# Last body of a fused Mamba and MLP layer: output steps made chunk by chunk, and all L products on VectorE

**Profile.** How to read it: one execution, slowest core, us unless ns; L and a number is a source line. 1 busy time by engine, 2 the same in 40 slices (tenths; PEclk the granted TensorE clock), 3 DMA queues, 4 the chain that set the end, 5 groups by cost and what they waited for, 6 DMA issues and landing times.

```text
span 942.2 us, 14331 instructions
## 1 busy us (share of the span) xinstructions
PE 823.2 (87%) x5257; PEld 563.4 (60%) x5257; DVE 673.5 (71%) x999; ACT 562.4 (60%) x1052; POOL 390.7 (41%) x329
## 2 busy tenths in 40 slices
PE   1989848999889997999889998999889997999775
PEld 1468624568556774568556775668556774568334
DVE  6268518886698748886689748886698748876555
ACT  1474237763867557763867447763867557763672
POOL 4052808522555038422565027522555038422342
PEclk9999959999999999999999999999999999999788
DMA  4343010030200320030200320030200310030100
GB/s 143 146 146 52 1 30 1 8 49 6 68 1 8 54 67 2 9 48 6 68 1 9 54 67 1 8 48 6 68 1 8 54 46 1 8 50 6 45 1 23
DMA packets 29590, 33.41 MB, mean 35 GB/s; under 512 B 7376, under 2 KB 24272, under 8 KB 29136
## 3 DMA queue, kind: packets, MB, share of 16 engines
q1 hardware_dynamic: 29520, 32.50, 14.6%
HBM read 23.81 MB, written 8.68 MB: 34 GB/s over the span
## 4 chain that ended last, share of the span: by engine, by line
PE 59%; DVE 25%; ACT 5%; issue 5%; POOL 4%; SPq 2%; DMA 1%; DVEq 0%; POOLq 0%; ACTq 0%
PE ps L552 24%; PE ps L560 14%; DVE acc L1076 8%; DVE lm L382 6%; PE ps L598 5%; PE ps L579 4%; PE ps L734 3%; PE ps L512 2%; PE ps L742 2%; ACT lm L897 2%; DVE inter L1099 1%; ACT lm L899 1%; PE ps L606 1%; DVE xnt_l L1087 1%; DVE res L1178 1%
## 5 line engine op out<-in xcount | busy, mean ns | idle before, releaser
L897 ACT ACTIVATE lm<-ps 128x512 f32<-128x512 f32 x256 | 152.0, 594 | 151.7 <-PE ps L579 150.9
L382 DVE TENSOR_TENSOR lm<-lm,gm 128x512 f32<-128x512 f32 x200 | 168.1, 843 | 71.0 <-ACT lm L899 70.9
L899 ACT ACTIVATE lm<-lm 128x512 f32<-128x512 f32 x256 | 161.6, 631 | 8.0
L1076 DVE SCALAR_TENSOR_TENSOR acc<-pre,cw,acc 128x512 f32<-128x512 f32 x144 | 158.1, 1098 | 8.1 <-ACT halo L852 8.0
L598 PE MATMUL ps<-lm,xpad 128*32 128x128 f32 x2048 | 109.9, 290 | 37.9 <-DVE y L1064 19.2
L382 POOL TENSOR_TENSOR lm<-lm,gm 128x512 f32<-128x512 f32 x56 | 75.8, 1354 | 137.9 <-ACT lm L899 137.9
L560 PE MATMUL ps<-wdn,inter 128*128 128x256 f32 x512 | 122.9, 383 | 0.0
L579 PE MATMUL ps<-segr,segl 128*128 128x512 bf16 x256 | 99.6, 395 | 23.5 <-DMA segr<-a_parts 16.0
L598 PEld LDWEIGHTS ps<-lm,xpad 128*32 128x32 f32 x2048 | 41.7, 109 | 126.8 <-issue 80.7
L811 ACT ACTIVATE th<-ps 128x512 f32<-128x512 f32 x96 | 57.1, 595 | 96.3 <-PE ps L552 94.6
L552 PE MATMUL ps<-xnt_h,wgu_h 128*128 128x512 f32 x256 | 111.5, 435 | 1.9 <-DVE wgu_l L1047 1.5
(11 more groups left out here) (170 smaller groups left out, 1451.2 us busy)
## 6 DMA issues: line engine op xcount, KB each, us to landing
e_sb<-e_rows SPq DMA_DIRECT2D x64, 128.0 KB, 5.2
xin<-in_hidden_states SPq DMA_DIRECT2D x16, 256.0 KB, 4.0
res<-in_hidden_states SPq DMA_DIRECT2D x16, 256.0 KB, 3.1
out<-res SPq DMA_DIRECT2D x16, 256.0 KB, 2.3
spline_w<-wv SPq DMA_DIRECT2D x3, 1032.0 KB, 4.9
segl<-a_parts SPq DMA_DIRECT2D x96, 8.0 KB
segr<-a_parts SPq DMA_DIRECT2D x96, 8.0 KB
raw_in<-in_in_proj_w SPq DMA_DIRECT2D x1, 1376.0 KB, 6.5
```

The lines of the kernel that those rows point to most:

```text
L382: return eng.tensor_tensor(slot, slot, gm[:, k // G, :].unsqueeze(1).broadcast_to([P, 4, P]), ALU.mult)
L897: nc.scalar.activation(slot, pseg[k % 2][:], ACT.Relu).then_inc(sm["seg_read"], 1)
L899: nc.scalar.activation(slot, slot, ACT.Exp, scale=-1.0).then_inc(sm["l_ready"], 1)
L1076: ins = V.scalar_tensor_tensor(a, pre[:, j % 2, :, k:k + ST_B], cw[:, j, k:k + 1], a, ALU.mult, ALU.add)
```

**Timings so far.**

| what | value |
|---|---|
| time, median of 3 executions | 941.44 us (940.93 to 946.51) |
| the profiled execution, own time | 943.97 us |
| its span in the trace | 942.2 us |
| busy share of the span: PE, DVE, ACT, POOL | 87%, 71%, 60%, 41% |
| mean granted TensorE clock | 0.971 of full speed |
| stretch of the last body in the trace | 872.6 to 942.2 us |

**Computes.**

```python
A_cum = jnp.cumsum(Ad, axis=-1)
L = jnp.exp(_segment_sum(Ad))
G = jnp.einsum('bclhn,bcshn->bclsh', Cm, Bm)
M = G * jnp.transpose(L, (0, 2, 3, 4, 1))            # the "L products"
Y_diag = jnp.einsum('bclsh,bcshp->bclhp', M, xdt)
...
Y_off = jnp.einsum('bclhn,bchpn->bclhp', Cm, states) * jnp.transpose(state_decay, (0, 2, 3, 1))[..., None]
y = (Y_diag + Y_off).reshape(b, nc * CHUNK, HEADS, HEAD_DIM) + D_res     # skip term
y = y[:, :s].reshape(b, s, INTER)
y = y * jax.nn.silu(gate)                                                # gate
var = jnp.mean(y * y, axis=-1, keepdims=True)
y = y * jax.lax.rsqrt(var + EPS) * norm_w                                # norm
return y @ out_proj_w.T                                                  # output projection
...
x = x + _L0_attn_ref(xn, ...) + _L0_ffn_ref(xn, ...)                     # residual
```

**Modification.** In the last body (`r = NST - 1`, with `A` false) GpSimd makes no L products: `pool_m` is empty there, and VectorE makes all 32. The tail of that body is gone. In its place each chunk has its own skip term and gate (`gate_last`), squares (`square_last`), output projection into two other PSUM banks and sum of squares over features by four accumulated matmuls (`out_last`), copy of the sum (`sum_last`), root (`scale_last`), and scale and residual (`add_last`). The steps of chunk `q - 1` stand in fixed slots of chunk `q`; those of the last chunk follow the loop. The store waits for three and then four finished chunks.

```diff
...
-def m_by_dve(k):
-
-    return sum(i not in POOL_M for i in range(k + 1))
+def pool_m(r):
+    return POOL_M if r < NST - 1 else ()
+def m_by_dve(r, k):
+    before = r * sum(i not in POOL_M for i in range(NQ * G))
+    return before + sum(i not in pool_m(r) for i in range(k + 1))
+def block_of(q):
+    return cols(q).start // P
...
         o_psum y_off s_psum s_decayed s_ready y_sum
-        y_gated sq_ready sqs_ready ss_psum ss_ready rms_ready evac_done po_free
+        y_gated sq_ready sqs_ready fin_done ss_psum ss_ready rms_ready evac_done po_free
         act_step dve_step pool_step""".split()
...
         HB = ST_B // P
+        po_last = [psum[2][:].rearrange("p (t h) -> p t h", t=2), psum[3][:].rearrange("p (t h) -> p t h", t=2)]
...
+            def store_last():
+                for b in range(BATCH):
+                    sp.wait_ge(sm["fin_done"], NQ - BATCH + b + 1)
+                    sp.dma_start(out_st[b, NST - 1], res[:, b * HB:(b + 1) * HB, :]).then_inc(sm["st_out"], 16)
+                sp.wait_ge(sm["st_out"], 32 * NST)
             def load_res(s):
...
             load_res(NST - 1)
-            store(NST - 1)
+            store_last()
...
                 q, g = divmod(k, G)
-                if k in POOL_M:
+                if k in pool_m(r):
                     pe.wait_ge(sm["m_pool"], len(POOL_M) * r + POOL_M.index(k) + 1)
                 else:
-                    pe.wait_ge(sm["m_dve"], m_by_dve(NQ * G - 1) * r + m_by_dve(k))
+                    pe.wait_ge(sm["m_dve"], m_by_dve(r, k))
                 if g == 0:
...
+            def out_last(r, q):
+                c, n = cols(q), block_of(q)
+                if q == 0:
+                    pe.wait_ge(sm["pj_dve"], N_DVE * NST)
+                    pe.wait_ge(sm["pj_act"], N_ACT * NST)
+                    pe.wait_ge(sm["evac_done"], NST)
+                pe.wait_ge(sm["y_gated"], XB * r + q + 1)
+                for j in range(XB):
+                    last = nc.tensor.matmul(po_last[n // 2][:, n % 2, :], y[:, j, c], wo[:, j, :],
+                                            start=(j == 0 and n % 2 == 0), stop=(j == XB - 1), skip_group_check=True)
+                last.then_inc(sm["o_used"], 1)
+                pe.wait_ge(sm["sq_ready"], XB * r + q + 1)
+                for j in range(XB):
+                    last = nc.tensor.matmul(psum[0][:, n:n + 1], acc[:, q, j * P:(j + 1) * P], ones[:, 0:1],
+                                            start=(j == 0), stop=(j == XB - 1))
+                last.then_inc(sm["ss_psum"], 1)
             def body(s, A, B):
...
                                              start=True, stop=True).then_inc(sm["s_psum"], 1)
+                        if g == 6 and q and not A:
+                            out_last(r, q - 1)
                         if g == 7 and q < NQ - 1:
...
                             x_tok(q + 1, pm)
+                if not A:
+                    yd(r, NQ * G - 2)
+                    yd(r, NQ * G - 1)
+                    out_last(r, NQ - 1)
+                    return
                 for kind, j in tail(PE_TAIL, A, B):
...
+            def square_last(r, q):
+                if q == 0:
+                    act.wait_ge(sm["u_ready"], CB * NST)
+                act.wait_ge(sm["y_gated"], XB * r + q + 1)
+                nc.scalar.activation(acc[:, q, :].rearrange("p (j l) -> p j l", j=XB), y[:, :, cols(q)], ACT.Square,
+                                     scale=0.5).then_inc(sm["sq_ready"], 1)
+            def sum_last(r, q):
+                n = block_of(q)
+                act.wait_ge(sm["ss_psum"], r + q + 1)
+                nc.scalar.activation(ss_sb[:, n:n + 1], psum[0][:, n:n + 1], ACT.Copy).then_inc(sm["ss_ready"], 1)
             def body(s, A, B):
...
                         nc.scalar.activation(slot, slot, ACT.Exp, scale=-1.0).then_inc(sm["l_ready"], 1)
+                    if not A and q and k < NQ * G:
+                        if g == 4:
+                            square_last(r, q - 1)
+                        if g == 7:
+                            sum_last(r, q - 1)
                     if A and k in FILL[B]:
...
                         nc.scalar.activation(dl[:], acum[:], ACT.Exp).then_inc(sm["exp_acum"], 1)
+                if not A:
+                    square_last(r, NQ - 1)
+                    sum_last(r, NQ - 1)
+                    return
                 for kind, j in tail(ACT_TAIL, A, B):
...
+            def gate_last(r, q):
+                c = cols(q)
+                dve.wait_ge(sm["y_sum"], NQ * r + q + 1)
+                for j in range(XB):
+                    st.did(V.scalar_tensor_tensor(y[:, j, c], u[:, j, c], dsk[:, j:j + 1], y[:, j, c],
+                                                  ALU.mult, ALU.add))
+                st.wait()
+                V.tensor_tensor(y[:, :, c], y[:, :, c], gz[:, :, c], ALU.mult).then_inc(sm["y_gated"], 1)
+            def add_last(r, q):
+                n = block_of(q)
+                dve.wait_ge(sm["o_used"], XB * r + q + 1)
+                dve.wait_ge(sm["rms_ready"], r + q + 1)
+                V.scalar_tensor_tensor(res[:, n, :], po_last[n // 2][:, n % 2, :], rms[:, n:n + 1], res[:, n, :],
+                                       ALU.mult, ALU.add).then_inc(sm["fin_done"], 1)
             tapped = {}
...
                                             ALU.add).then_inc(sm["s_ready"], 1)
-                        if k not in POOL_M:
+                        if k not in pool_m(r):
                             dve.wait_ge(sm["l_ready"], 32 * r + k + 1)
...
                             y_sum(r, q - 1)
+                        if not A and g == 2 and q:
+                            gate_last(r, q - 1)
+                        if not A and g == 5 and q > 1:
+                            add_last(r, q - 2)
                         if g == 7 and q < NQ - 1:
...
                         last.then_inc(sm["scan_done"], 1)
+                if not A:
+                    y_sum(r, NQ - 1)
+                    gate_last(r, NQ - 1)
+                    add_last(r, NQ - 2)
+                    add_last(r, NQ - 1)
+                    return
                 for kind, j in tail(DVE_TAIL, A, B):
...
+            def scale_last(r, q):
+                n = block_of(q)
+                c = slice(n, n + 1)
+                pool.wait_ge(sm["ss_ready"], r + q + 2)
+                link(Gp.tensor_tensor(rms[:, c], ss_sb[:, c], eps_n[:, c], ALU.add))
+                link(Gp.tensor_tensor(rms[:, c], rms[:, c], half_neg[:, c], ALU.pow))
+                Gp.tensor_scalar(rms[:, c], rms[:, c], 0.5 * INTER ** 0.5, None,
+                                 ALU.mult).then_inc(sm["rms_ready"], 1)
             def body(s, A, B, more=True):
...
                     q, g = divmod(k, G)
-                    if B and k in POOL_M:
+                    if B and k in pool_m(r):
                         pool.wait_ge(sm["l_ready"], 32 * r + k + 1)
...
                         decayed_x(r, q)
+                        if not A and q > 1:
+                            scale_last(r, q - 2)
                     if B and g == 3:
...
                                      ALU.mult).then_inc(sm["pattern"], 1)
+                if not A:
+                    scale_last(r, NQ - 2)
+                    scale_last(r, NQ - 1)
+                    return
                 if B:
...
```

**Forecast.** The prediction took the last body's end as a chain through all engines, nearly in series. A tail 7.4 us shorter and a loop change of net 0, with some 4 us of doubt, gave 934.0 us, 80% range 930.0 to 939.5.

**After the run.** Change in run time: +0.47%.

The changed kernel takes 946.1 us (median of 20 executions, 942.7 to 949.1) against 941.2 us; the ratio is 1.0047, 95% interval 1.0031 to 1.0063. By the ratio it is slower by about 4.4 us; the two medians lie 4.9 us apart.

The account below looks back on a forecast made before the run.

Parts of the forecast that it names:

- The tail: End of the last body after the last sum of y: 17.8 us falls to 10.4 us, 7.4 us less.
- VectorE's products free TensorE of waits on GpSimd: Last body's loop: L products made by VectorE spare TensorE waits on GpSimd, about 2 us a chunk won.
- The loss: Last body's loop: TensorE gets 3.0 us more in three chunks where ScalarE needs segment sums; about 2 us a chunk lost.
- two things nearly cancel: Last body's loop: the gain from moved products and the loss from TensorE's added work net 0, some 4 us of doubt.
- The two terms: Last body's loop: moved products win about 2 us a chunk, TensorE's added output work loses about 2 us a chunk.
- full, but not over: Load in a 12.5 us chunk: VectorE goes from 7.46 to about 11 us, ScalarE from 9.73 to about 10.6.
- The way to the other side: Loop: TensorE's 3.0 us and the gate's 1.5 us chained in three chunks, products bringing nothing; 13.5 us growth, 947.5 us.

**Why the prediction was wrong.**

The main cause of the slower time: the tail became 6.6 us shorter, but chunks 1 to 3 of the last body became 11.2 us longer, and the larger part of that is TensorE's new work. In each of three chunks it makes a projection and a sum of squares, 2.7 us on the chain, just ahead of the segment sum for which ScalarE waits. Of the 11.2 us TensorE was busy for 8.7 more and idle for 2.5 more. With three quarters of that work left out for three chunks the kernel took 941.1 us in place of 946.1; with all of it kept, but placed where TensorE waits for the sum of y, it took 935.7 us, 0.9943 of the kernel before, where the changed kernel takes 1.0047 of it. The smaller part, 4.1 us, came with the L products moved to VectorE, for which the prediction had counted a gain.

The prediction was 934.0 us, 12.1 too low, and there the products weigh most. By the lengths in the profiled executions, and with the products taken first, they missed by 10.1 us (6 won forecast, 4.1 lost), the output steps in the loop by 1.1 (6 lost forecast, 7.1 found) and the tail by 0.8.

- **The tail, predicted as 10.4 us, 7.4 less than before: nearly right.** From the end of the last sum of y (932.99 us) to the end of the span it took 11.2 us, 6.6 less. The projection was mis-sized: 2.0 us predicted, 3.78 measured, in a stretch with granted clock 0.50, the low level (1.2 GHz), after TensorE had waited 2.69 us for the gate. The profile before had both prices: its last eight records took 1.97 us, its first 24 took 7.86, or 2.6 for eight. The skip term in four narrow pieces took 1.14 us and not 0.75. On the other side, from the copy of the sum to the add took 1.5 us and not 2.0, and from the end of the last add to the end of the span 2.6 us and not 3.4. So that the sum came near is partly luck.

- **The step that failed: "VectorE's products free TensorE of waits on GpSimd", with about 2 us a chunk won, 6 in three.** With the products moved and nothing else changed, chunks 1 to 3 took 4.1 us more (40.8 after 36.6), and the kernel took 946.1 us, 1.0058 of before. The gain was read from TensorE's waits on GpSimd, and these were 3.8 us in all in the three chunks, so by that reading 6 us were not there. Nor did the 3.8 us come: a wait names who came last, not when the next one would have come. TensorE's wait for VectorE's sum of y rose from 2.3 to 7.8 us, and all in all TensorE was idle for 2.1 us more. The other 2.1 us are the same matmuls taking longer, with a granted clock of 0.76 in chunk 3 in place of 1.00.

- **Why the wait moved.** VectorE's queue has the moved product of slot 1 ahead of the sum of y in three chunks, and that of slot 7 ahead of the next chunk's filling in two of them. Taking the sum and the filling first in the changed kernel cut the wait for the sum from 2.6 to 1.4 us a chunk and gave back 0.23%, with intervals that overlap. The Trainium skill, Perfetto Trace Analysis, section "Tensor Engine Instruction", calls VectorE, ScalarE and GpSimd strict FIFO; the trace agrees, with the sum of y at 887.12 us behind a product from 886.14 us.

- **The loss, about 2 us a chunk or 6 in three, was the right mechanism, mis-sized.** The projection and the sum of squares have 2.7 us in the chain of each of three chunks, 8.1 us together; from the kernel with the moved products alone to the changed kernel the three chunks grew by 7.1 us. So "two things nearly cancel" failed by the side that was to win.

- **The two terms have no value apart from each other.** With the output steps in the loop and the products left on GpSimd, the three chunks grew by 13.8 us over before, and moving the products then takes 2.6 us off. Part of it is GpSimd's queue: the root's three small steps, 1.6 us with gaps, stand there ahead of a product for which TensorE waits 2.24 us. That kernel took 948.9 us, 0.3% over the changed one, but the intervals overlap.

- **VectorE and ScalarE "full, but not over": about right, and of little use.** VectorE had 10.0 to 10.3 us of work a chunk (11 predicted), ScalarE 9.4 to 9.9 (10.6 predicted). Neither is full in chunks of 15 to 16.7 us.

- **The way to the other side came near in number, by luck.** It was given as 947.5 us, with the 3.0 us of TensorE and the 1.5 us of gate in the chain in three chunks and the products bringing nothing. TensorE's part came true. The gate is not in the chain of chunks 1 to 3, and the products cost 4.1 us in its place. The profile before had a sign of TensorE's part: in chunks 1 to 3 ScalarE waited 7.4 us in all for TensorE's segment sums, so there was little room to put work in front of one.

- **The clock.** The prediction had no term for it. In chunk 3 before, the product with the state ran at the full level (granted clock 1.00, 2.4 GHz) and took 1.16 us; in the changed kernel it ran at 0.50 and took 2.08 us, 1.7 us after TensorE's wait for the sum of y had ended. In chunks 1 and 2 it took 2.08 us in both kernels. With the projection in that wait it took 1.16 us in chunks 2 and 3, and still 2.08 in chunk 1, where nothing fills the wait. These two products and the last projection (3.78 and 1.99 us) differ by 3.6 us between the two places of the projection. How much of the 9.8 us (by the ratios) that the other place of the projection gave is the place, and how much the clock that came with it, no run here separates. The windows over the product with the state in chunk 3, before and changed:

```profile
916.27:917.40 1.13, 1.13 (x13) 0.98 (x9) 0.83 (x2) 0.30 (x1) 0.00 (x0) 1.00 0.00 0
...
920.81:922.85 2.04, 2.04 (x13) 1.80 (x9) 1.21 (x2) 0.74 (x2) 0.00 (x0) 0.50 0.00 0
```

**What to carry to other kernels.**

Work moved from the end into a loop was paid nearly in full here (2.7 of 2.9 us a chunk) where it stood ahead of an output for which another engine waits; look in the timeline for the slot in which the engine that does the work already waits, and put it there. A wait on one engine is worth only its distance to the next wait behind it, so before moving work off a late engine read what else the receiving queue would then hold back. Price a gain by no more than the waits that the trace has in all. The two halves of a change need not add up: try each alone and both together.

**What the runs showed of the hardware.**

VectorE and GpSimd slowed each other. The skip term of a chunk, four pieces of 128x128, took 1.13 us with GpSimd idle, and 2.19 us over GpSimd's product of 1.26 us. An L product that started 0.9 us into GpSimd's decay of x (886.14 us in the changed kernel) took 1.06 us, and 0.69 alone; the one that had started 0.17 us ahead of that decay (885.05 us) took 0.68, and the decay 1.43. With the moved products alone, a decay that started ahead of the L product beside it took 1.06 us (883.86). So in these rows the one of the two that started second took longer. VectorE's sum of y, with one input in PSUM, took 0.69 us under a decay of x (901.72 us in the kernel before). The Trainium skill, GPSIMD Engine Reference, section "Specifications", says that GpSimd shares its SBUF interfaces with VectorE and contends with instructions of two SBUF inputs; the skip term and the L product have two, and the trace agrees.

GpSimd's power step on 128x1 took 0.57 us; the one of before, on 128x4, took 1.04.
